# One sorted group behind the attention instead of two, with rows that carry their residual, gate and place

**Profiler page.** How to read it: one execution, slowest core, us unless ns; L and a number is a source line. 1 busy time by engine, 2 the same in 40 slices (tenths; PEclk the granted TensorE clock), 3 DMA queues, 4 the chain that set the end, 5 groups by cost and what they waited for, 6 DMA issues and landing times.

```text
span 193.1 us, 4846 instructions
## 1 busy us (share of the span) xinstructions
PE 164.7 (85%) x1549; PEld 118.2 (61%) x1549; DVE 112.2 (58%) x429; ACT 83.5 (43%) x179; POOL 77.6 (40%) x117
## 2 busy tenths in 40 slices
PE   7889888999999999999999998999998899891000
PEld 2556665776866876876877675667886666670000
DVE  0394965357758757557557689554767754265131
ACT  2254356656646546556555666534223223220000
POOL 7446161400801841841802806434324100676470
PEclk9999999999999999999999999999999999997555
DMA  5999999999999970100100100136446458789554
GB/s 142 229 282 351 343 413 417 416 419 414 420 413 419 415 291 12 54 3 0 58 0 5 54 2 3 59 111 194 145 143 228 136 167 258 230 265 317 184 155 143
DMA packets 23846, 40.12 MB, mean 208 GB/s; under 512 B 3622, under 2 KB 16270, under 8 KB 23822
## 3 DMA queue, kind: packets, MB, share of 16 engines
q1 hardware_dynamic: 17120, 31.02, 44.4%
q10 hardware_dynamic: 5166, 4.60, 7.6%
q0 software_dynamic: 1536, 4.20, 6.9%
HBM read 12.81 MB, written 27.00 MB: 206 GB/s over the span
## 4 chain that ended last, share of the span: by engine, by line
PE 59%; DVE 13%; DMA 9%; POOL 6%; issue 5%; DVEq 3%; ACT 1%; POOLq 1%; SPq 1%; ACTq 0%
PE bank L995 8%; PE bank L955 8%; PE s_ps L905 7%; PE bank L925 7%; PE bank L886 5%; POOL xn L407 4%; DMA bk_sb<-in_L_xattn_bk_dram 4%; DMA xn<-sorted_y,back 3%; PE bank L982 3%; PE bank L964 3%; PE bank L1021 3%; DMA sorted_y<-ys 2%; DVE ys L744 2%; PE bank L1040 2%; DVEq L737 2%
## 5 line engine op out<-in xcount | busy, mean ns | idle before, releaser
L487 ACT ACTIVATE probs<-s_ps 77x512 f32<-77x512 f32 x64 | 32.7, 591 | 20.3 <-PE s_ps L909 20.3
L582 DVE TENSOR_REDUCE smax<-bank 128x4 f32<-128x308 f32 x64 | 26.2, 472 | 16.8 <-PE bank L886 16.6
L332 POOL TENSOR_TENSOR rstd<-mv,minus_half 128x2 f32<-128x2 f32 x8 | 5.7, 709 | 59.3 <-DVE mv L562 59.3
L407 POOL DMA_INDIRECT xn<-sorted_y,back x16 | 15.9, 991 | 21.7 <-DMA sorted_y<-ys 17.4
L905 PE MATMUL s_ps<-qT,kz 32*77 32x256 f32 x256 | 23.4, 389 | 0.6 <-ACT nmaxT L458 0.6
L495 ACT COPY xsT<-s_ps 128x256 f32<-128x256 f32 x30 | 11.1, 374 | 28.8 <-PE s_ps L1031 21.8
L1040 PE MATMUL bank<-we_sb,xsT 128*128 x76 | 20.9, 397 | 1.4 <-ACT xsT L495 1.3
L376 POOL DMA_INDIRECT sorted_x<-xn,row x16 | 16.2, 1014 | 9.2 <-DVE row L687 5.8
L925 PE MATMUL bank<-probs,vaug 77*32 77x256 f32 x256 | 17.3, 385 | 0.0
L955 PE MATMUL bank<-xnT,wq_sb 128*128 128x256 f32 x64 | 15.4, 384 | 1.7 <-DVE smax L582 0.8
L995 PE MATMUL bank<-wo_sb,attnT 128*128 128x256 f32 x64 | 15.8, 390 | 0.0
(11 more groups left out here) (128 smaller groups left out, 290.0 us busy)
## 6 DMA issues: line engine op xcount, KB each, us to landing
sorted_x<-zeros SPq DMA_DIRECT2D x18, 1024.0 KB, 17.7
xs<-sorted_x SPq DMA_DIRECT2D x30, 128.0 KB, 2.7
sorted_y<-ys ACTq DMA_DIRECT2D x30, 128.0 KB, 2.9
x_sb<-in_x_dram SPq DMA_DIRECT2D x8, 256.0 KB, 8.3
we_sb<-in_L_ffn_expert_w_dram SPq DMA_DIRECT2D x8, 256.0 KB, 6.6
out_dram<-x_sb SPq DMA_DIRECT2D x7, 256.0 KB, 2.3
be_sb<-in_L_ffn_expert_b_dram SPq DMA_DIRECT2D x8, 128.0 KB, 6.3
ctx_sb<-in_ctx_dram ACTq DMA_DIRECT2D x2, 231.0 KB
```

The source lines that it names most:

```text
L407: g.indirect_dma_start(xn2[:, b, t % T], None, sorted_y[n][:, :], bass.IndirectOffsetOnAxis(ap=back[:, t:t + 1].bitcast(U32), axis=0)).the ...
L487: a.activation(probs[:, n % U].rearrange("p r s -> p (r s)"), s_ps[r][0:SK, :], ACT.Exp).then_inc(S["exp"], 1)
L582: v.tensor_reduce(smax[:, i, 4 * r:4 * r + 4], bank_of["mx", b, k][:, 0:4 * SK].rearrange("p (h k) -> p h k", k=SK), AX_X, ALU.max).then_i ...
```

**Old kernel.**

- time, median of 3 runs: 195.21 us (194.35 to 195.41)
- profiled execution: time / span: 194.8 us / 193.1 us
- TensorE, VectorE, ScalarE, GpSimd busy: 85%, 58%, 43%, 40%
- DMA: bytes, mean rate: 40.12 MB, 208 GB/s
- zero fill (sorted_x<-zeros): 18 transfers of 1024 KB
- mean granted TensorE clock: 0.956 of full speed

**Task.**

```python
x = x + xattn(layernorm(x), ctx)       # x (8, 256, 256), ctx (8, 77, 192), 16 heads of 16
x = x + ffn(layernorm(x))              # mixture of 8 experts, the best one per row

def ffn(x, router_w, router_b, expert_w, expert_b):
    xt = x.reshape(b * s, h)                                      # 2048 rows of 256
    probs = softmax(xt @ router_w + router_b)                     # (2048, 8)
    gate, idx = max(probs), argmax(probs)
    out_all = einsum('th,ehd->ted', xt, expert_w) + expert_b      # expert_w (8, 256, 256)
    return gate[:, None] * out_all[t, idx[t]]
```

**Change tried.** All batches form one sorted group of 23 tiles, whose tiles come behind the sort of the last batch. A sorted row has 514 numbers instead of 256: the normalized row, the residual row, the gate and the row's place in the output, as an integer. VectorE applies gate and residual when it takes a tile from PSUM, and GpSimd writes each tile's rows straight to the output by an indirect DMA; padding rows carry a place out of bounds. The biases of router and experts are put in the weights' last row, whose old values are taken from all rows, while the last number of each normalized row is one. The scatters of batches 0 to 5 are issued in steps 6 and 7.

```diff
-    GROUPS = (range(0, 5), range(5, B))
+    GROUPS = (range(0, B),)
+    NG = len(GROUPS)
...
-    ZT, FT = 4, 8
+    ZT, FT = 2, 8
-    XRING, YRING = 6, 6
-    BEHIND = 6
+    RING = 9
+    X2, GATE, TOKEN, ROW = DM, 2 * DM, 2 * DM + 1, 2 * DM + 2
+    ONE = DM - 1
+    NOWHERE = 1 << 20
+    SCATTERS = {6: (0, 1, 2, 3), 7: (4, 5)}
...
-    sorted_x = [nc.dram_tensor(f"sorted_x{g}", (NE * CAP[g] + NE * P, DM), F32, kind="Internal").ap()
-                for g in range(2)]
-    sorted_y = [nc.dram_tensor(f"sorted_y{g}", (SLOTS[g] * P, DM), F32, kind="Internal").ap() for g in range(2)]
+    sorted_x = [nc.dram_tensor(f"sorted_x{g}", (NE * CAP[g] + NE * P, ROW), F32, kind="Internal").ap()
+                for g in range(NG)]
...
+            if step == L:
+                plan = [("pv", k, 1), ("S", L, 0), ("S", L, 1), ("oT", k, 0), ("oT", k, 1), ("x2T", k - 1, 0),
+                        ("S", L, 2), ("aT", k, 0), ("S", L, 3), ("lg", k - 1, 0), ("wo", k, 0), ("pv", L, 0),
+                        ("pv", L, 1), ("rank", k - 1, 0)]
...
-        TAIL = [("pv", L, 1), *tiles(0, 1), ("oT", L, 0), ("oT", L, 1), *tiles(1, 2), ("aT", L, 0), ("x2T", E, 0),
-                *tiles(2, 3), ("wo", L, 0), ("lg", E, 0), *tiles(3, 6), ("x2T", L, 0), ("rank", E, 0),
-                *tiles(6, 7), ("lg", L, 0), *tiles(7, 9), ("rank", L, 0), *tiles(9, ST)]
+        TAIL = [("oT", L, 0), ("oT", L, 1), ("x2T", E, 0), ("aT", L, 0), ("lg", E, 0), ("wo", L, 0), ("rank", E, 0),
+                ("x2T", L, 0), ("lg", L, 0), ("rank", L, 0), *tiles(0, ST)]
...
-                    if n >= XRING:
-                        sp.wait_ge(S["xsT"], n - XRING + 1)
-                    sp.dma_start(xs[n % XRING][:], sorted_x[g][bass.ds(first, P), :]).then_inc(s_xs[n % XRING], 16)
...
+                    if n >= RING:
+                        sp.wait_ge(s_put[n % RING], 16 * (n // RING))
+                    sp.dma_start(xs[n % RING][:], sorted_x[g][bass.ds(first, P), :]).then_inc(s_xs[n % RING], 16)
...
+            def less_last(e):
+                if e == 0:
+                    pool.wait_ge(S["we"], 16 * 2 * NE)
+                g.tensor_tensor(we_sb[:, :, e], we_sb[:, :, e], we_last[:, e].unsqueeze(1).broadcast_to([P, C, DM]),
+                                ALU.subtract).then_inc(S["we_less"], 1)
+            def put(n):
+                pool.wait_ge(S["y_sb"], n + 1)
+                g.indirect_dma_start(out_rows[:, :],
+                                     bass.IndirectOffsetOnAxis(ap=xs[n % RING][:, TOKEN:TOKEN + 1].bitcast(U32), axis=0),
+                                     ys[n % RING][:], None, bounds_check=B * SQ - 1,
+                                     oob_is_err=False).then_inc(s_put[n % RING], 16)
...
-                if valid(k):
+                if valid(k) and k < E:
                     norm2(k)
-                if valid(k - 1):
-                    scatter(k - 1)
+                elif k == E:
+                    spread2(k)
...
+                for b in SCATTERS.get(step, ()):
+                    scatter(b)
+            for kind, n, _ in TAIL:
+                if kind == "wo":
+                    spread2(n)
+                elif kind == "rank":
+                    scatter(n)
+                elif kind == "tile":
+                    put(n)
...
+            def take_y(n):
+                if n >= RING:
+                    dve.wait_ge(s_put[n % RING], 16 * (n // RING))
                 dve.wait_ge(S["y"], n + 1)
+                v.scalar_tensor_tensor(out=ys[n % RING][:], in0=bank_of["tile", n, 0][:, 0:DM],
+                                       scalar=xs[n % RING][:, GATE:GATE + 1], in1=xs[n % RING][:, X2:X2 + DM],
+                                       op0=ALU.mult, op1=ALU.add).then_inc(S["y_sb"], 1)
```

More of the change, by code:

```diff
@@ L37, in xattn_moe_kernel @@
     QRING = 3
-    GROUPS = (range(0, 5), range(5, B))
-    group_of = [0 if b in GROUPS[0] else 1 for b in range(B)]
+    GROUPS = (range(0, B),)
+    NG = len(GROUPS)
+    group_of = {b: g for g in range(NG) for b in GROUPS[g]}
     CAP = [len(g) * SQ for g in GROUPS]
@@ L44, in xattn_moe_kernel @@
     SLOTS = [n + NE - 1 for n in GT]
-    FIRST = [0, SLOTS[0]]
+    FIRST = [sum(SLOTS[:g]) for g in range(NG)]
     ST = sum(SLOTS)
-    ZT, FT = 4, 8
+    ZT, FT = 2, 8
     FILLS = [(NE * cap // P + NE) // FT for cap in CAP]
-    XRING, YRING = 6, 6
-    BEHIND = 6
+    RING = 9
[3 more added lines that the diff above has]
+    SCATTERS = {6: (0, 1, 2, 3), 7: (4, 5)}
     assert DM == 256 and SQ == 256 and T == 2 and C == 2 and B % 2 == 0 and DH * PAR == GR
     x_v = x.rearrange("b (p i) d -> b p i d", i=T)
-    out_v = out.rearrange("b (p i) d -> b p i d", i=T)
-    sorted_x = [nc.dram_tensor(f"sorted_x{g}", (NE * CAP[g] + NE * P, DM), F32, kind="Internal").ap()
-                for g in range(2)]
-    sorted_y = [nc.dram_tensor(f"sorted_y{g}", (SLOTS[g] * P, DM), F32, kind="Internal").ap() for g in range(2)]
+    out_rows = out.rearrange("b s d -> (b s) d")
+    sorted_x = [nc.dram_tensor(f"sorted_x{g}", (NE * CAP[g] + NE * P, ROW), F32, kind="Internal").ap()
+                for g in range(NG)]
     with ExitStack() as ctx:
@@ L79, in xattn_moe_kernel @@
         iota_t = sb("iota_t", [P, max(SLOTS)])
-        iota_rows = [sb(f"iota_rows{g}", [P, NE, GT[g]]) for g in range(2)]
-        region = [sb(f"region{g}", [P, NE]) for g in range(2)]
+        iota_rows = [sb(f"iota_rows{g}", [P, NE, GT[g]]) for g in range(NG)]
+        region = [sb(f"region{g}", [P, NE]) for g in range(NG)]
         half_of = sb("half_of", [P, RG, PAR])
@@ L100, in xattn_moe_kernel @@
         bo_sb = sb("bo_sb", [P, DM])
-        br_sb = sb("br_sb", [P, NE])
-        be_sb = sb("be_sb", [P, NE, DM])
+        wr_last = sb("wr_last", [P, NE])
+        we_last = sb("we_last", [P, NE, DM])
         ctx_sb = sb("ctx_sb", [SK, B, DC])
@@ L127, in xattn_moe_kernel @@
         rstd2 = sb("rstd2", [P, B, T])
-        xn2 = sb("xn2", [P, B, T, DM])
+        xrow = sb("xrow", [P, B, T, ROW])
+        gate_sum = sb("gate_sum", [P, NT])
         xn2T = sb("xn2T", [P, C, 2, SQ])
-        lg = sb("lg", [P, NT, NE])
         lgm = sb("lgm", [P, NT, NE])
@@ L135, in xattn_moe_kernel @@
         cand = sb("cand", [P, NT, NE])
-        gate = sb("gate", [P, NT])
         ohg = sb("ohg", [P, NT, NE])
         oh = sb("oh", [P, B, T + 1, NE], BF16)
-        filled = [sb(f"filled{g}", [P, NE]) for g in range(2)]
+        filled = [sb(f"filled{g}", [P, NE]) for g in range(NG)]
         row_e = sb("row_e", [P, T, NE])
@@ L143, in xattn_moe_kernel @@
         row = sb("row", [P, NT], I32)
[L144 to L149, removed]
+        over = [sb(f"over{g}", [P, NE, GT[g]]) for g in range(NG)]
+        tiles_of = sb("tiles_of", [P, NG, NE])
+        prefix = sb("prefix", [P, NG, NE, NE])
+        end_tile = sb("end_tile", [P, NG, NE])
+        past = [sb(f"past{g}", [1, SLOTS[g], NE]) for g in range(NG)]
+        before_it = [sb(f"before_it{g}", [1, SLOTS[g], NE]) for g in range(NG)]
         exp_f = sb("exp_f", [1, ST])
         exp_of = sb("exp_of", [1, ST], I32)
-        rest = sb("rest", [1, 2, NE])
+        rest = sb("rest", [1, NG, NE])
         tile_f = sb("tile_f", [1, ST])
         tile_row = sb("tile_row", [1, ST], I32)
[L155 to L162, removed]
+        zeros = sb("zeros", [P, ZT, ROW])
+        xs = [sb(f"xs{n}", [P, ROW]) for n in range(RING)]
+        ys = [sb(f"ys{n}", [P, DM]) for n in range(RING)]
         xsT = [sb(f"xsT{n}", [P, DM]) for n in range(2)]
-        names = ("idle zeroed ident masks parity slots pick vaug_set wq wk wv bk bq bv wo bo router we be bqs bkp bvb "
+        names = ("idle cleared zeroed ident masks parity slots pick vaug_set wq wk wv bk bq bv wo bo router we wr_less wr_b we_less we_b bqs bkp bvb "
                  "ctxT ctxT_sb kT kz_act kz_dve xT xT_sb q q_sb "
@@ L168, in xattn_moe_kernel @@
                  "scores exp pv pv_sb oT rec onorm aT aT_sb wo_ps x2 bn2 ag2 var2 rstd2 xn2 x2T x2T_sb "
-                 "lg_ps lg oh out "
-                 "sort_c oh_z zeros rank row_e filled row st back_st back xsT xsT_sb y y_sb comb").split()
+                 "lg_ps oh token one elg sum gate "
+                 "sort_c oh_z zeros rank row_e filled row st xsT xsT_sb y y_sb").split()
         S = {n: sem("s_" + n) for n in names}
         s_ctx = [sem(f"s_ctx{i}") for i in range(2)]
-        s_xs = [sem(f"s_xs{i}") for i in range(XRING)]
-        s_ys = [sem(f"s_ys{i}") for i in range(YRING)]
-        s_back = [sem(f"s_back{b}") for b in range(B)]
+        s_xs = [sem(f"s_xs{i}") for i in range(RING)]
+        s_put = [sem(f"s_put{i}") for i in range(RING)]
         s_rt = [sem(f"s_rt{b}") for b in range(B)]
[L177 to L182, removed]
+        s_zfill = [sem(f"s_zfill{g}") for g in range(NG)]
+        s_scattered = [sem(f"s_scattered{g}") for g in range(NG)]
+        s_exp_of = [sem(f"s_exp_of{g}") for g in range(NG)]
+        s_tile_row = [sem(f"s_tile_row{g}") for g in range(NG)]
```

(166 more changed lines are left out.)

56 lines of the change are left out of this document (21 added, 35 removed).

**Effect.** Slower: a run takes 5.4% more time than it did.

The changed kernel takes 205.4 us (median, 203.75 to 206.03) beside 194.98 us for the kernel before, a ratio of 1.0545 with a 95% interval of 1.0496 to 1.0594. It is 5.5% slower; 189 us was forecast. Some executions of a kernel are slower at a lower clock: the medians here are over all executions, the ratios leave those out.

What follows compares the result with a forecast made beforehand. The bound was the chain from the eighth batch's attention through sorting and experts to the last write. Rows near 142 us plus the terms behind them reached 187.8 us; 1.7 us more gave 189.5, stated as 189 us, between 183 and 196.

Steps and rivals of the forecast that it cites:

- the rows of the last batch near 142 us: Sorted places of the eighth batch's rows, estimated known near 142 us because the tiles leave that batch's attention.
- forecast sum of 187.8 us: End of the last write on the predicted chain, at 187.8 us, before 1.7 us between span and time.
- The tail: From the last batch's rows to the end: scatters, load, first tile, 22 tiles and last write, 45.8 us forecast.
- Scatters and landing: Behind the last rows: two scatters at 1.25 us of issue and a landing near 2.7 us, reaching 147.2 us.
- The loads: First sorted tile's load, with twice the bytes: 3.2 us instead of 2.7 us, reaching 150.4 us.
- The first tile: Its transposes, copy, matmuls and eviction bring 153 us, with 2 us allowed for the first tiles at 1.2 GHz.
- the other 22 tiles: Tiles behind the first, TensorE and GpSimd overlapping: 1.3 us each, 28.6 us in all, to 183.6 us.
- the last write: Final indirect write: 0.95 us to issue, about 2.8 us to land, 0.4 us behind it, ending at 187.8 us.
- The rival: Zero fill growing to 35.8 MB, at 300 GB/s, holds GpSimd's scatters and norms: 203 us; slower had chance 0.16.
- the wait behind the sort: TensorE idle some ten microseconds before the first tile, so first tiles run at 1.2 GHz; 2 us allowed.
- GpSimd's writes: Indirect write of each tile, 1.25 us of GpSimd, overlapping TensorE's 1.35 us, at 1.3 us a tile.

**Why the prediction was wrong.**

**The main cause.** The kernel became 5.5% slower because two things that had hidden the sort were given up. First, the zero fill doubled to 36 MB and ended at 121 us, and the first scatter waits for all of it, so that the scatters did not go out batch by batch but stood as a block of eight in GpSimd's queue, 10 us, ahead of the norm factor that the last batches need. With the fill cut to the 10.5 MB that these inputs need and each batch scattered in its own step the kernel took 198.5 us, and the ratio fell from 1.0545 to 1.0172, some 7.3 us of 195; the cut fill alone gave 203.2 us (1.0401). Second, all tiles stand behind the last sort, and nothing fills the way from it to the first tile. With the tiles of batches 0 to 4 made a group of their own again and mixed into the last attention as well, the kernel took 192.8 us and the ratio fell further from 1.0172 to 0.9871, some 5.9 us. What is left of the change, rows that carry residual, gate and place and go straight to the output, gains 1.3%, some 2.5 us, with a fill of 21 MB that is again enough for these inputs only. 7.3 + 5.9 - 2.5 is 10.7 us, the whole loss up to rounding (5.45% of 195 us is 10.6 us); the split belongs to this order of undoing the steps.

**The step that failed: the rows of the last batch near 142 us.** The prediction put them there because the change takes the tiles out of that batch's attention. They were known at 154.1 us, 12 us later, and this is most of the 15.6 us by which the span of 203.4 us passed the forecast sum of 187.8 us. The prediction took the tiles off TensorE and left GpSimd's queue out of this sum. Even with the cut fill and the scatters in their own steps the rows were known at 146.2 us, only 1.8 us before those of the old kernel (148.0 us): that stretch is a chain from engine to engine, and the nine tiles had mostly stood in its gaps. TensorE waits 3.7 us there for the last batch's norm with nothing to do.

**The tail: each term near, the sum 3.5 us short.** From the rows to the end 45.8 us were forecast and 49.3 us measured. Scatters and landing took 5.8 us instead of 5.2. The loads took 5.3 instead of 3.2: TensorE turns the second tile ahead of the first tile's product, and the second tile's load of 3.1 us began 2.2 us after the landing, behind SyncE's waits and address reads. The first tile took 3.8 instead of 4.6, the other 22 tiles 30.0 instead of 28.6, and the last write 4.5 instead of 4.2. At 1.29 us from one write to the next, 22 tiles are 28.3 us; the rest is pauses. In the longest, 1.0 us at 182 us, GpSimd waited behind a load whose buffer, one of nine, came free only when an earlier write had landed; SyncE waited 4.9 us in all for such buffers. The kernel before needs 45.1 us from its rows to the end with 21 tiles and two more trips through memory, since its first group's tiles run at once: in the 15 us after 145 us TensorE was busy for 13.3 us before and 3.2 us after. The 14.9 us between the last sort and the first write are more than what the change saved behind the last matmul (18.6 us before, 6.0 us after). The prediction counted this wait, but set the whole against a row time that was too early.

**The rival: right in its place, wrong in its size.** The prediction's one way to a slower kernel was that the larger fill holds GpSimd's scatters and the norms behind them, at 203 us if it ran at 300 GB/s. The fill ran near 400 GB/s and ended at 121 us instead of the 107 us worked out from 415 GB/s, and GpSimd waited 3.4 us for it. With the fill cut and the order kept, TensorE's wait for the norm shrank from 7.1 to 3.9 us, and the kernel was still at 203.2 us. So part of the delay was the fill, and what was left was the issue of eight scatters in a row. Slower got a chance of 0.16, though the order of GpSimd's queue could be read from the diff. That 203 us stands near the measured 205.4 us is luck: it was worked out for 300 GB/s.

**The clock.** The granted clock fell to half (1.2 GHz) in the wait of 7.1 us and was not full again before the first tiles; the prediction had this only for the wait behind the sort. The Trainium skill says in "TensorE: Matmul & The Clock Gate", Part 1, that a hardware monitor halves the clock of an idle array; the trace agrees: TensorE did nothing from 130 to 135 us, where the mean clock was 0.63 of full, and the clock was 0.50 from 135 to 165 us. The last batch's output projection took 1.99 us with the fill cut and a scatter in each step, where the clock had not yet fallen, and 3.76 us in the changed kernel. Its whole price stays open: 87 matmuls of no use in the waits held the clock only in part, some of them stood ahead of the first tile, and the time was 206.4 us.

**GpSimd's writes.** They were forecast to overlap with TensorE at 1.3 us a tile and took 1.36 us. With plain writes from ScalarE's queue in their place, which leave the rows in sorted order, and with the cut fill, the kernel took 197.1 us instead of 198.5 us, 0.7% less by the medians and 1.1% by the ratios: a cost, but not the cause.

**What to carry to other kernels.**

Before taking a stage out of a pipeline, ask what it was covering: two groups meant more tiles and more copies, and the first group's tiles ran while the second was sorted. When work moves in time, read the in-order queue of every engine that issues it for what then stands behind it; here eight scatters of 1.27 us stood ahead of one factor of 0.7 us, and taking the scatters out of its way brought more (203.2 to 198.5 us) than cutting the bytes they waited for (205.4 to 203.2 us). A wait can be paid again in a slower clock behind it: behind 7.1 us of waiting, work that takes 1.99 us at full clock took 3.76 us.

**What was not expected.**

The fill does not end at once. DMA in the kernel after, 108 to 123 us in 40 slices of 0.375 us:

```profile
GB/s 406 406 373 384 395 439 373 417 428 362 384 439 373 373 406 340 197 252 263 252 230 88 22 66 22 22 22 22 22 22 22 33 22 22 22 0 0 0 0 0
```

From 116.3 to 121.1 us 22 GB/s are left, about a sixteenth of the rate before, as if one of the 16 DMA engines were still at work for 4.8 us; GpSimd's wait ended behind it, at 122.65 us. The Trainium skill says in "DMA: Bandwidth & Descriptors", Latency and other measured facts, that engines 7 and 15 are usually the slower ones in traces. As a best guess it puts this down to descriptors that software writes, while the page of the profile lists this fill in a hardware queue (q1 hardware_dynamic), and no view here shows which engine it was.

In every run with one group and indirect writes the 22 issues from the first to the last indirect write took 29.7 to 30.1 us, although the first of them began anywhere between 161.7 and 169.0 us.
